# Self-attention six instead of eight sequences ahead, the next first residual made in mid-turn, the last tail reordered

## The edit

While the products of position i run, TensorE and ScalarE now do the last two sequences of position i+1 and the first six of i+2; before turn 0 five of position 1 are done. The attention results `pv_sb` lie in two buffers and `h1` in one. The sums, the first residual, the moments and the scales of position i+1 are made in the middle of turn i, on GpSimd between its score and its value products. In the first turn the bias rows are made between the halves of the first residual. ScalarE writes h2 at the start of a turn and makes the head exponential behind its sixth step. In the last turn two routings and their weights stand inside the turn, and the residual that GpSimd made for sequences 4 to 7 is VectorE's. Lines moved unchanged are left out.

```diff
@@ -156,8 +156,8 @@
         GROUP_L = (slice(0, OWN), slice(OWN, SEQS))
         early = ctx.enter_context(ExitStack())
         expo = [sb(f"expo{u}", [P, POS, P], scope=early) for u in range(2)]
-        pv_sb = sb("pv_sb", [P, SEQS, D + 1], scope=early)
-        h1 = [sb("h1_even", [P, SEQS, D], scope=early)]
+        pv_sb = [sb(f"pv_sb{u}", [P, SEQS, D + 1], scope=early) for u in range(2)]
+        h1 = sb("h1", [P, SEQS, D], scope=early)
         nw = sb("n_work", [P, SEQS, D], scope=early)
         qkv_mov = sb("qkv_w_by_part", [P, 3, D], scope=early)
         WIDE = QKV + SEQS * EXPERTS
@@ -273,19 +272,26 @@
             def done3(i):
                 return parts3(i)[-1][0] + 1
 
+            AHEAD, LATE = 5, 6
+
+            def steps(i):
+                turn = [(i + 1, l) for l in range(AHEAD if i == 0 else LATE, SEQS)]
+                turn += [(i + 2, l) for l in range(LATE)]
+                return [(j, l) for j, l in turn if j < POS]
+
             s_order, t_order = [], []
-            for j in range(2):
-                for l in range(SEQS):
-                    s_order += [("n", j, l, 0), ("n", j, l, 1)]
-                    if j == 1 and l in (1, 2):
-                        s_order += [("p", 0, l - 1, x) for x in range(2 * l)]
+            for l in range(SEQS):
+                s_order += [("n", 0, l, 0), ("n", 0, l, 1)]
+            for l in range(AHEAD):
+                s_order += [("n", 1, l, 0), ("n", 1, l, 1)]
+                if l in (1, 2):
+                    s_order += [("p", 0, l - 1, x) for x in range(2 * l)]
             t_order += [("q", 0, 0), ("q", 0, 1)]
             for i in range(POS):
+                for j, l in steps(i):
+                    s_order += [("n", j, l, 0), ("n", j, l, 1)]
                 if i >= 2:
                     t_order += [("g", i - 2, 0), ("g", i - 2, 1)]
-                if i + 2 < POS:
-                    for l in range(SEQS):
-                        s_order += [("n", i + 2, l, 0), ("n", i + 2, l, 1)]
                 if i + 1 < POS:
                     t_order += [("q", i + 1, 0), ("q", i + 1, 1)]
                     s_order += [("p", i + 1, 0, x) for x in range(2)]
@@ -405,11 +411,10 @@
 
                     def first_residual(i):
                         pool.wait_ge(rec_ready, done1(i))
-                        if i >= 2:
-                            pool.wait_ge(n2_ready, done1(i - 2))
-                            pool.wait_ge(h2_ready, done1(i - 2))
-                        h = h1[i % 2]
-                        pool.tensor_tensor(h[:], pv_sb[:, :, 0:D],
+                        pool.wait_ge(n2_ready, done1(i - 1))
+                        pool.wait_ge(h2_ready, done1(i - 1))
+                        h = h1
+                        pool.tensor_tensor(h[:], pv_sb[i % 2][:, :, 0:D],
                                            rec[:].unsqueeze(2).broadcast_to([P, SEQS, D]),
                                            ALU.mult).then_inc(pv_read, 1)
                         pool.wait_ge(pv_read, done1(i))
@@ -489,20 +494,17 @@
                     for i in range(POS):
                         for n in range(4):
                             score_product(i, n)
-                        if i == 0:
-                            first_residual(1)
+                        if i >= 1:
+                            scales_h3(i - 1, *parts3(i - 1)[0])
                         if i + 1 < POS:
+                            first_residual(i + 1)
                             scales_h2(i + 1)
                         for n in range(4):
                             value_product(i, n)
-                        if i >= 1:
-                            scales_h3(i - 1, *parts3(i - 1)[0])
-                        if i == POS - 1:
-                            scales_h3(i, *parts3(i)[0])
-                        if i + 2 < POS:
-                            first_residual(i + 2)
-                        third_residual(i)
-                    scales_h3(POS - 1, *parts3(POS - 1)[1])
+                        if i + 1 < POS:
+                            third_residual(i)
+                    for k, ls in parts3(POS - 1):
+                        scales_h3(POS - 1, k, ls)
 
                 @block.scalar
                 def _(act):
@@ -581,10 +583,10 @@
                                 bias=shift_col[:]).then_inc(s_read, 1)
 
                     def copy_pv(j, l):
-                        if j >= 1 and l % OWN == 0:
-                            act.wait_ge(pv_read, l // OWN + 1 if j == 1 else done1(j - 1))
+                        if j >= 2 and l == 0:
+                            act.wait_ge(pv_read, done1(j - 2))
                         act.wait_ge(pv_done, SEQS * j + l + 1)
-                        act.activation(pv_sb[:, l, :], pv_ps[:, 0:D + 1], ACT.Copy).then_inc(pv_copied, 1)
+                        act.activation(pv_sb[j % 2][:, l, :], pv_ps[:, 0:D + 1], ACT.Copy).then_inc(pv_copied, 1)
 
                     def copy_t(*what):
                         turn = t_turn(*what)
@@ -685,42 +689,45 @@
                         if l == 2:
                             copy_t("q", 0, 1)
                             keep_keys_values(0, 1)
-                        if l in (5, 6):
-                            h2_of(0, *parts1(0)[l - 5])
-                    copy_pv(1, SEQS - 1)
-                    HEAD_AT = {0: 3, 1: 6}
+                    HEAD_BEHIND = 5
+                    last = POS - 1
                     for i in range(POS):
-                        if i + 2 < POS:
-                            for l in range(SEQS):
-                                attend(i + 2, l)
-                                if i >= 3 and l < 2:
-                                    expert_rows(i - 3, i - 3, GROUP_L[l], l == 1)
-                                if i >= 2 and l in (2, 3):
-                                    n3_of(i - 2, i - 2, GROUP_L[l - 2], l == 3)
-                                if i >= 2 and l in (4, 5):
-                                    copy_t("g", i - 2, l - 4)
-                                if HEAD_AT.get(i) == l:
-                                    head_exp(i)
-                            copy_pv(i + 2, SEQS - 1)
-                        else:
+                        turn = steps(i)
+                        for n in range(max(len(turn), 2)):
+                            if n < len(turn):
+                                attend(*turn[n], i == 0 or n > 0)
+                            if n < 2:
+                                if i == 0:
+                                    h2_of(0, *parts1(0)[n])
+                                else:
+                                    h2_of(i, i + 1, GROUP_L[n], n == 1)
+                            if i == 3 and n in (2, 3):
+                                expert_rows(0, 0, GROUP_L[n - 2], n == 3)
+                            if i in (2, 3) and n in (4, 5):
+                                n3_of(i - 2, i - 2, GROUP_L[n - 4], n == 5)
+                            if n == HEAD_BEHIND:
+                                head_exp(i)
+                            if i in (2, 3) and n in (6, 7):
+                                copy_t("g", i - 2, n - 6)
+                        if turn:
+                            copy_pv(*turn[-1])
+                        if i >= POS - 2:
                             expert_rows(i - 3, i - 3, ALL_L)
                             n3_of(i - 2, i - 2, ALL_L)
                             copy_t("g", i - 2, 0)
                             copy_t("g", i - 2, 1)
-                        if i not in HEAD_AT:
                             head_exp(i)
+                        if i == last:
+                            gate_exp(*parts3(i - 2)[0])
+                            expert_rows(i - 2, i - 2, ALL_L)
                         if i + 1 < POS:
                             n2_of(i + 1, *parts1(i + 1)[0])
                             for g in range(2):
                                 copy_t("q", i + 1, g)
                             for g in range(2):
                                 keep_keys_values(i + 1, g)
-                        if i >= 2:
-                            gate_exp(*parts3(i - 2)[0])
-                        if i + 1 < POS:
-                            h2_of(i + 1, *parts1(i + 1)[0])
-                    last = POS - 1
-                    expert_rows(last - 2, last - 2, ALL_L)
+                            if i >= 2:
+                                gate_exp(*parts3(i - 2)[0])
                     n3_of(last - 1, last - 1, ALL_L)
                     copy_t("g", last - 1, 0)
                     copy_t("g", last - 1, 1)
@@ -728,12 +735,12 @@
                     expert_rows(last - 1, *parts3(last - 1)[0])
                     n3_of(last, *parts3(last)[0])
                     copy_t("g", last, 0)
+                    gate_exp(*parts3(last)[0])
                     n3_of(last, *parts3(last)[1])
-                    gate_exp(*parts3(last)[0])
                     copy_t("g", last, 1)
```

(166 more changed lines are left out.)

## The computation

```python
h = _L0_tok_ref(x, L0_tok_kernel)
h = h + _L0_attn_ref(_layernorm(h))      # o = softmax(n n^T) n, times n
h = h + _L0_ffn_ref(_layernorm(h), ...)  # here: h + n(h)
h = h + _L1_attn_ref(_layernorm(h), L1_attn_W, L1_attn_b)
h = h + _L1_ffn_ref(_layernorm(h), ...)  # route by argmax, W1, relu, W2, then sorted by route
def _L1_attn_ref(emb, W, b):
    ft = jnp.einsum('lbe,oe->lbo', emb, W) + b          # q, k, v of 8 heads of 16
    scores = jnp.einsum('bld,bmd->blm', q, k) * scaling
    mask = scores == 0
    attn = jax.nn.softmax(jnp.where(mask, -jnp.inf, scores), axis=-1)
    return jnp.einsum('blm,bmd->bld', jnp.where(mask, 0, attn), v)
```

## The kernel as it stood

| what | us |
|---|---|
| median of 3 runs | 605.76 (605.48 to 606.06) |
| the profiled execution, its span | 604.85, 603.1 |
| busy: TensorE, VectorE, ScalarE, GpSimd | 436.5, 425.1, 283.7, 317.1 |
| VectorE starts the products of turns 1 to 5 at | 196.40, 237.34, 287.29, 331.68, 372.39 |
| its last pair of value sums ends, its last weight | 411.5, 436.2 |
| GpSimd, of one turn: scales of h3, first residual, scales of h2 | 2.4, 6.5, 6.1 |
| GpSimd, four score or four value products | 9.3 |
| granted TensorE clock of full speed, 240 to 330 and 375 to 435 | 0.81 to 0.96, 0.50 |

### Its profile

The page is one execution under the profiler, slowest core; times in us unless marked ns, Lnnn a source line. Parts: engine busy times, 40 slices in busy tenths (PEclk is TensorE's granted clock), DMA queues, the critical chain, the costliest instruction groups (busy, mean ns, idle before and its releaser), DMA issues. The chain is left out here.

```text
span 603.1 us, 10514 instructions
## 1 busy us (share of the span) xinstructions
PE 436.5 (72%) x3106; PEld 401.9 (67%) x3106; DVE 425.1 (70%) x889; ACT 283.7 (47%) x704; POOL 317.1 (53%) x284
## 2 busy tenths in 40 slices
PE   4979998989997878968965343303322499999995
PEld 4978998988995876966963331203312398888884
DVE  6687775643676998948988999994269745555554
ACT  3446667657655656656747238013500143433330
POOL 3665460044577949819949955472028777710000
PEclk9989999999998898898988558555555599999998
DMA  4001420000000000000200201102180466655551
GB/s 142 27 26 51 172 32 1 2 1 2 1 1 28 8 2 11 25 1 2 71 1 0 70 2 40 30 0 64 35 238 1 129 180 192 196 168 156 151 154 39
DMA packets 37314, 36.95 MB, mean 61 GB/s; under 512 B 7228, under 2 KB 26844, under 8 KB 37132
## 3 DMA queue, kind: packets, MB, share of 16 engines
q1 hardware_dynamic: 35612, 32.82, 18.3%
q0 software_dynamic: 1504, 3.08, 2.2%
q10 hardware_dynamic: 144, 0.38, 0.2%
HBM read 27.00 MB, written 9.27 MB: 60 GB/s over the span
## 5 line engine op out<-in xcount | busy, mean ns | idle before, releaser
L1142 PE MATMUL scores_ps<-nT_all 128*128 128x128 f32 x576 | 74.1, 280 | 8.2 <-ACT expo L578 8.2
L473 POOL TENSOR_TENSOR pool_products<-pool_probs,values 128x1024 f32<-128x1024 f32 x24 | 55.5, 2347 | 46.3 <-DVE pool_probs L959 46.3
L1151 PE MATMUL pv_ps<-n_aug,expo 128*128 128x129 f32 x576 | 76.2, 284 | 2.8 <-ACT pv_sb L587 2.8
L1142 PEld LDWEIGHTS scores_ps<-nT_all 128*128 128x128 f32 x576 | 70.3, 196 | 10.1 <-ACT expo L578 9.0
L1151 PEld LDWEIGHTS pv_ps<-n_aug,expo 128*128 128x128 f32 x576 | 71.4, 199 | 3.7 <-issue 3.1
L1466 PE MATMUL y_ps<-w_sb,hidden_T 128*128 x432 | 58.9, 279 | 4.3 <-DVE y_bias L1647 2.4
L463 POOL TENSOR_TENSOR pool_products<-queries_keys 128x1024 f32<-128x1024 f32 x24 | 55.9, 2366 | 11.4 <-ACT values L644 11.4
L1457 PE MATMUL hT_ps<-xT_sorted,w_now 128*128 x432 | 59.8, 282 | 1.5 <-DVE hidden_T L1638 0.7
L578 ACT ACTIVATE expo<-scores_ps,shift_col 128x384 f32<-128x384 f32 x96 | 53.5, 576 | 14.7 <-PE scores_ps L1142 11.5
L1466 PEld LDWEIGHTS y_ps<-w_sb,hidden_T 128*128 128x128 f32 x432 | 52.5, 192 | 7.3 <-issue 7.1
L1422 POOL DMA_INDIRECT h_all<-expert_rows,source x47 | 47.7, 1014 | 17.1 <-issue 8.8
(11 more groups left out here) (230 smaller groups left out, 1052.4 us busy)
## 6 DMA issues: line engine op xcount, KB each, us to landing
w_now<-w SPq DMA_DIRECT2D x54, 256.0 KB, 3.1
expert_rows<-h_all SPq DMA_DIRECT2D x6, 512.0 KB, 4.3
out<-y SPq DMA_DIRECT2D x46, 64.0 KB
x_in<-xT SPq DMA_DIRECT2D x7, 375.0 KB, 3.0
h_rows<-h SPq DMA_DIRECT2D x5, 512.0 KB, 3.3
w_sb<-w SPq DMA_DIRECT2D x1, 2048.0 KB, 8.0
h_all<-expert_rows,source POOLq DMA_INDIRECT x47
tokw_sb<-tok_w SPq DMA_DIRECT2D x3, 192.0 KB, 5.3
```

Of the source, the lines that this page charges most:

```text
L473: pool.tensor_tensor(pooled[:, n, :].rearrange("p (h c m) -> p h c m", h=HEADS, m=SEQS), pool_probs[:, n].unsqueeze(2).broadcast_to([P, HE ...
L1142: last = pe.matmul(bank[:, m * P:(m + 1) * P], nT_all[:, l, at:at + P], nT_all[:, l, j * P:(j + 1) * P], start=True, stop=True)
L1151: last = pe.matmul(pv_ps[:, 0:D + 1], expo[l % 2][:, m, :], n_aug[:, l, m, :], start=(m == 0), stop=(m == POS - 1))
```

## Timing with the edit

The edit cost 1.6% of the run time.

The changed kernel takes 615.38 us, the median of 4 runs (615.17 to 616.84), against 605.91 us before (605.48 to 606.32): ratio 1.0162, 95% interval 1.0144 to 1.0179. It is slower by 9.5 us. The profiled execution's span is 613.5 us against 603.1.

What follows compares the result with a forecast made beforehand. Between about 145 and 436 us, VectorE and the TensorE-ScalarE loop were taken to alternate in ending last. Terms -5.5 + 9 - 10.7 = -7.2, and about 1.5 us more won, gave 597 us, range 585 to 607.

Steps and rivals of the forecast that it cites:

- The mechanism of the middle turns: Turns 2 to 4: gate exponential behind values, behind mid-turn scales, makes 48 us each, 144 against 135.05; 9 us lost.
- Turn 1 stays at 41: Turn 1, between turn 0 and the middle turns: its length was forecast to stay at 41 us.
- The late head exponential of turn 2: Turn 2: the exponential, waited for 7.86 us, moves to mid-turn; listed under what the change removes.
- The tail: After the last value sums at 411.5 us: 24.7 us falls to about 12, with 2 us in turn 5; 10.7 won.
- Turn 0: Before turn 0's projections: nine score sequences instead of eleven, two fewer at 2.77 us each; 5.5 us won.
- The 1.5 us from the earlier first residual: Extra gain of about 1.5 us, added to the sum of -7.2, from making the first residual earlier.
- The strongest way to the other side: GpSimd's value products and cold TensorE stretch turns 1 to 4 to 200 us, tail wins 8: 616 us; slower given 0.11.

## Afterwards

### Why the prediction was wrong

The forecast was 597 us, between 585 and 607, and faster; it is 615.38 us, 9.5 us slower. The main cause of the loss is the first residual of the next position, made in mid-turn on GpSimd between its score and its value products. The scales that normalize that residual (the scales of h2) then end about 28.5 us into turns 3 and 4 and 33.6 into turn 2; before, the last of them started 16.8 us into turn 3. The next position's rows, projections, values and behind them the gate exponential all queue behind those scales, and VectorE stood still 25.2 us in three turns for that exponential. Runs bear it out. With eight sequences ahead and the head exponential inside the steps, the kernel took 621.37 us with the residual in mid-turn and 610.88 with it at the end of the turn: 10.5 us. With the head exponential of turns 2 and 3 behind all their sequences in both, the kernel with the mid-turn residual took 615.12 us and the one with the residual at the end of the turn 594.33: 20.8 us. These two also differ in six against eight sequences ahead and in the place of the head exponential in turns 0 and 1; turns 2 to 4 alone took 153.6 against 129.3 us. Undoing the residual's place also put GpSimd's scales of h3 back behind those of h2, and how the gain divides between the two no run shows.

- **The mechanism of the middle turns was named and mis-sized.** The step was "28 + 15 + 5 = 48 us each, 144 together against 135.05": the scales ready 28 us into a turn, 15 from there to the gate weight, 5 behind it. Turns 2 to 4 took 54.5, 50.3 and 49.0, 153.8 together: a loss of 18.7 us, not 9. Of the 9.8 us missed, 6.5 are in turn 2. There GpSimd's scales of h3, put ahead of the first residual, waited 6.61 us for ScalarE to have read the older ones into the n3 rows. The step summed durations, allowed 1.5 us for waits and left out that guard. It also rounded its own rows down: 15.4 us to the start of the gate weight and 5.6 from there to the next turn (281.68 to 287.29) would have made 49 us a turn. In turn 3 it is 28.5 us to the end of the scales, 16.1 to the gate weight and 5.6 behind it:

```profile
317.40 3.19 ACT L600 ACTIVATE n_work<-h,shift_n,scale_n 128x128 f32<-128x128 f32 x8 [1.36 <-POOL shift_n L446]
...
333.15 0.28 ACT L652 ACTIVATE exp_logit<-gate_ps 128x64 f32<-128x64 f32 x1
```

  These two rows are ScalarE's of the changed kernel in turn 3: the gate exponential runs when all values are copied, though VectorE had routed its input by 319.7. The Trainium skill, page "PSUM — Partial Sum Buffer", section "Engine vs sequencer instructions", says that the queues of ScalarE, VectorE and GpSimd are strictly first in, first out. The trace agrees with it by those 13.4 us. With the exponential moved ahead of the copies the changed kernel took 605.57 us; the same move in the kernel before took 612.62, since its input was not ready there.
- **"Turn 1 stays at 41" missed by 2.1 us.** It took 43.1. The scales came 27.4 us in, and the n2 rows waited 1.25 us for them.
- **The late head exponential of turn 2 was listed as removed by its move to mid-turn; the move has a cost.** VectorE's wait of 7.86 us went, but ScalarE, which enters a turn up to 5.8 us ahead of VectorE, then stands at that exponential with sequences still behind it: 8.90 us in turn 3 of the changed kernel, and TensorE 8.1. In the changed kernel this is hidden under the later scales: the exponential of turns 2 and 3 put back alone gave 615.12 us. With the residual at the end of the turn and eight sequences ahead it held the kernel at 610.88 us, and with the exponential back in all turns too it took 594.33, of which turn 1 gave 3.7 us. The prediction had no term for it.
- **The tail was over-counted.** The step was 24.7 us down to 12, with 2 us more in turn 5: 10.7 won. From the start of turn 5 to the last weight it is 59.9 us against 64.0: 4.1 won. The tail behind the last value sums took 14.9, not 12, and turn 5 up to their end grew by 5.9 us, not 2: the routing moved into it cost 2.0 us of work and a wait of 3.86 for its logits.
- **Turn 0 was right to 0.6 us,** 5.5 forecast and 4.9 won. With eight sequences ahead and all else as changed the kernel took 621.37 us, so six ahead is worth about 6. The 1.5 us from the earlier first residual were 0.3.
- **The strongest way to the other side, 616 us, came nearest, by other means.** It laid the stretch on GpSimd's value products and on a slow TensorE clock. GpSimd waited 11.92 and 12.80 us in turns 2 and 3 for VectorE's value sums when its products were done, so these held nothing. The granted clock between 240 and 380 us was 0.76 of full speed against 0.79 before; no run tests what that costs.

What stays open is how the other parts of the change share in making the kernel with both steps undone 12 us faster than the kernel before. Of these, 4.4 us are the last turn and tail and 6.4 turn 2. In turn 2 of the kernel before, TensorE waited 2.17 us behind the h2 rows, and the gate's product held it for 1.8 between two sequences; in the kernel with both steps undone neither stands there, but no run tests either alone.

### What to carry to other kernels

When work that was ready a turn ahead is made in the turn that needs it, write down when its last output comes and what queues behind that on each in-order engine, guards on small reused buffers included; the sum of durations here was short by 9.8 us in three turns. Ask of each instruction moved in a queue whether its input is ready there and what stands behind it: the gate exponential put early won 9.8 us in one kernel and lost 7 in the other. Where two chains end within a few microseconds of each other, undoing one can show nothing (0.3 us here for the head exponential alone, less than the 2 us over which the executions of that kernel spread), so undo them one by one and together.

### What the runs showed that was not expected

The kernel before was not at its limit in turn 2. With the first residual and the head exponential back in their old places and the rest as changed, ScalarE's h2 rows stand between the steps and the gate's product behind them. TensorE's work for eight sequences then ran from 234.37 to 257.11, 22.7 us, busy 22.98 us of the 23 from 235 on at a granted clock of 1.00. In the kernel before, it took 29.1 us, 236.36 to 265.50, busy 25.87 us of the 30 from 237 on at 0.94. The granted clock fell to 0.77 in the 15 us of projections behind it in both kernels, where TensorE was busy 11.78 us before and 12.07 with the two steps undone.
